# Two norms in a fused attention and mixture-of-experts kernel: x kept in SBUF, one norm's statistics taken in groups at the start, the other's root by Newton steps on VectorE

### What is the reference?

```python
# x (64, 64, 256), ctx (64, 64, 64), float32; 32 query heads, 8 key heads, D = 8
x = x + attention(layernorm(x), ctx, ctx)          # softmax over 64 context positions
h = layernorm(x).reshape(4096, 256)
probs = softmax(h @ gate_w)                        # 32 experts
w, sel = top_k(probs, 8); w = w / sum(w)
# each token goes to its 8 experts (a capacity of 2048 a expert), in the order of its number
g, u = xg @ w_gate[e], xg @ w_up[e]                # 256 -> 96
y = (silu(g) * u) @ w_down[e]                      # 96 -> 256
x = x + sum over its experts of w * y
layernorm(x) = (x - mean(x)) / sqrt(var(x) + 1e-5) # over the 256 columns
```

### Which lines change?

All of x is loaded straight into the SBUF tile `x1`, in six groups of tiles; the loads of x per frame into `x_q` and `x_r` are gone, and the attention's output is added to `x1` in place. The first norm's statistics and roots are computed for a group of tiles at a time in the first frames, with one GpSimd power a group. The second norm's root is found on VectorE from a bit-pattern start and three Newton steps. GpSimd's frame holds only scatters, all 8 in a row. The line number in a row (`row_named`) is written right after the slots. The two constant loads are issued by ScalarE.

```diff
+GROUPS = ((0, 1), (1, 4), (4, 8), (8, 16), (16, 24), (24, 32))
+NEWTON = 3
...
+            load_x(0)
             frame(Step(-2, 1, 2))
+            load_x(1)
             frame(Step(-1, 0, 2))
+            load_x(2)
+            load_x(3)
             frame(Step(-1, 1, 2))
+            load_x(4)
+            load_x(5)
...
         def _(pool):
+            for g, (first, end) in enumerate(GROUPS):
+                pool.wait_ge(var1_made, g + 1)
+                pool.tensor_tensor(rstd1[:, first:end], var_eps1[:, first:end], half[:, first:end],
+                                   ALU.pow).then_inc(rstd1_made, 1)
...
-                    send(u, 0, sent_first)
-                if lo < hi:
-                    pool.wait_ge(var_made, t.n + 3)
...
-                    pool.tensor_tensor(rstd[:, lo:hi], var_eps[:, lo:hi], half[:, lo:hi],
-                                       ALU.pow).then_inc(rstd_made, 1)
-                if s.at(-4).within(NT):
-                    send(s.at(-4), sent_first, K)
+                    send(u, 0, K)
...
         def _(dve):
+                def first_norms(g):
+                    first, end = GROUPS[g]
+                    dve.wait_ge(x_in[g], 16)
+                    for i in range(first, end):
+                        dve.bn_stats(stats1[:, i, :], x1[:, i * E:(i + 1) * E]).then_inc(stats1_made, 1)
+                    dve.wait_ge(stats1_made, end)
+                    for i in range(first, end):
+                        dve.bn_aggr(mean_var1[:, i, :], stats1[:, i, :]).then_inc(aggr1, 1)
+                    dve.wait_ge(aggr1, end)
+                    dve.tensor_scalar(var_eps1[:, first:end], mean_var1[:, first:end, 1], EPS, None,
+                                      ALU.add).then_inc(var1_made, 1)
+                    dve.wait_ge(rstd1_made, g + 1)
+                    dve.scalar_tensor_tensor(out=shift1[:, first:end], in0=mean_var1[:, first:end, 0], scalar=-1.0,
+                                             in1=rstd1[:, first:end], op0=ALU.mult, op1=ALU.mult
+                                             ).then_inc(shift1_made, 1)
+                if isinstance(t.n, int) and t.n == -2:
+                    first_norms(0)
...
-                    dve.bn_stats(stats[:, 1, :], x_q[k][:, :]).then_inc(stats1, 1)
...
-                    dve.bn_aggr(mean_var[:, 1, :], stats[:, 1, :]).then_inc(aggr1, 1)
...
-                    dve.tensor_scalar(var_eps[:, lo:hi], mean_var[:, lo:hi, 1], EPS, None,
-                                      ALU.add).then_inc(var_made, 1)
+                if rear.within(NT):
+                    steps = 3 + 2 * NEWTON
+                    done_steps = rear.n * steps
+                    dve.wait_ge(aggr2, rear.n + 1)
+                    dve.tensor_scalar(var_eps2[:, :], mean_var2[:, 1:2], EPS, None, ALU.add).then_inc(root_step, 1)
+                    dve.tensor_scalar(neg_half[:, :], mean_var2[:, 1:2], EPS, -0.5, ALU.add,
+                                      ALU.mult).then_inc(root_step, 1)
+                    dve.wait_ge(root_step, done_steps + 1)
+                    dve.tensor_scalar(root[0][:, :].bitcast(I32), var_eps2[:, :].bitcast(I32), -0.5, ROOT0, ALU.mult,
+                                      ALU.add).then_inc(root_step, 1)
+                    for i in range(NEWTON):
+                        if i == NEWTON - 1 and due(rear.n):
+                            dve.wait_ge(row_normed, rear.n)
+                        dve.wait_ge(root_step, done_steps + 3 + 2 * i)
+                        dve.scalar_tensor_tensor(out=excess[:, :], in0=root[i][:, :], scalar=neg_half[:, 0:1],
+                                                 in1=root[i][:, :], op0=ALU.mult, op1=ALU.mult
+                                                 ).then_inc(root_step, 1)
+                        dve.wait_ge(root_step, done_steps + 4 + 2 * i)
+                        dve.scalar_tensor_tensor(out=root[i + 1][:, :], in0=excess[:, :], scalar=1.5,
+                                                 in1=root[i][:, :], op0=ALU.add, op1=ALU.mult
+                                                 ).then_inc(root_step, 1)
+                    dve.wait_ge(root_step, done_steps + steps)
+                    dve.scalar_tensor_tensor(out=shift2[:, :], in0=mean_var2[:, 0:1], scalar=-1.0,
+                                             in1=root[NEWTON][:, :], op0=ALU.mult, op1=ALU.mult
+                                             ).then_inc(shift2_made, 1)
                 if placed_t.within(NT):
...
                     dve.tensor_scalar(slot[k.r][:, :], row[k.r][:, KEYS:KEYS + K], -1.0, float(KEY0), ALU.mult,
                                       ALU.add).then_inc(slots_made, 1)
+                    dve.tensor_scalar(row[k.r][:, ROW - 1:ROW], row[k.r][:, ROW - 1:ROW],
+                                      float(4 * P * K), None, ALU.add).then_inc(row_named, 1)
                 if front.within(NT):
                     keys_low(0)
                     keys_low(1)
                 if t.within(NT):
                     unit_max(1)
-                if lo < hi:
...
-                    dve.scalar_tensor_tensor(out=shift[:, lo:hi], in0=mean_var[:, lo:hi, 0], scalar=-1.0,
-                                             in1=rstd[:, lo:hi], op0=ALU.mult, op1=ALU.mult).then_inc(shift_made, 1)
                 if t.within(NT):
                     unit_sub(1)
...
-                    dve.tensor_scalar(row[k.r][:, ROW - 1:ROW], row[k.r][:, ROW - 1:ROW],
-                                      float(4 * P * K), None, ALU.add).then_inc(row_named, 1)
...
+                if isinstance(t.n, int) and t.n + 3 < len(GROUPS):
+                    first_norms(t.n + 3)
```

More of the change, by code:

```diff
@@ L43 @@
 EPS = 1e-5
+ROOT0 = float(0x5F3759DF)
+NEWTON = 3
+GROUPS = ((0, 1), (1, 4), (4, 8), (8, 16), (16, 24), (24, 32))
 SCALE = float(D) ** -0.5
@@ L119, in run_frames, with group_of @@
         frame(Step(n // ring, n % ring, ring))
+def group_of(tile):
+    return next(g for g, (first, end) in enumerate(GROUPS) if first <= tile < end)
 def due(value):
     return not isinstance(value, int) or value > 0
-def at_most(value, most):
-    return min(value, most) if isinstance(value, int) else value
 def load_values(nc, engine, values, most):
@@ L191, in build @@
         sb = allocate(phase_a)
-        x_q = [sb(f"x_q{i}", [P, E]) for i in range(2)]
-        x_r = [sb(f"x_r{i}", [P, E]) for i in range(2)]
         ctx_t = [sb(f"ctx_t{i}", [P, KV * D]) for i in range(2)]
@@ L206, in build @@
         att = sb("att", [P, E])
[L207 to L212, removed]
+        stats1 = sb("stats1", [P, NT, 6])
+        mean_var1 = sb("mean_var1", [P, NT, 2])
+        var_eps1 = sb("var_eps1", [P, NT])
+        half = sb("half", [P, NT])
+        rstd1 = sb("rstd1", [P, NT])
+        shift1 = sb("shift1", [P, NT])
+        stats2 = sb("stats2", [P, 6])
+        mean_var2 = sb("mean_var2", [P, 2])
+        var_eps2 = sb("var_eps2", [P, 1])
+        neg_half = sb("neg_half", [P, 1])
+        root = [sb(f"root{i}", [P, 1]) for i in range(NEWTON + 1)]
+        excess = sb("excess", [P, 1])
+        shift2 = sb("shift2", [P, 1])
         x2_t = sb("x2_t", [P, 2, P])
@@ L319, in build @@
         weights_in = sem("weights_in")
-        x_q_in = sems("x_q_in", 2)
-        x_r_in = sems("x_r_in", 2)
+        x_in = sems("x_in", len(GROUPS))
         ctx_in_s = sems("ctx_in_s", 2)
@@ L336, in build @@
         attended = sems("attended", 2)
-        stats1 = sem("stats1")
-        stats2 = sem("stats2")
+        stats1_made = sem("stats1_made")
         aggr1 = sem("aggr1")
+        var1_made = sem("var1_made")
+        rstd1_made = sem("rstd1_made")
+        shift1_made = sem("shift1_made")
+        stats2_made = sem("stats2_made")
         aggr2 = sem("aggr2")
-        var_made = sem("var_made")
-        rstd_made = sem("rstd_made")
-        shift_made = sem("shift_made")
+        root_step = sem("root_step")
+        shift2_made = sem("shift2_made")
         inv_made = sem("inv_made")
@@ L408, in _, with load_x @@
         def _(sp):
-            sp.dma_start(con[:, :], const).then_inc(consts_in, 16)
-            sp.dma_start(gw[:, :, :], gate_w.rearrange("(c p) e -> p c e", p=P)).then_inc(consts_in, 16)
+            def load_x(g):
+                first, end = GROUPS[g]
+                sp.dma_start(x1[:, first * E:end * E].rearrange("p (i e) -> p i e", e=E),
+                             xf[first * P:end * P, :].rearrange("(i p) e -> p i e", p=P)).then_inc(x_in[g], 16)
             def load_weights(e):
@@ L423, in load_front @@
                 k = t.r
-                if due(t.n - 1):
-                    sp.wait_ge(q_normed, t.n - 1)
-                sp.dma_start(x_q[k][:, :], xf[bass.ds(t.n * P, P), :]).then_inc(x_q_in[k], 16)
                 if due(t.n - 1):
@@ L447, in frame @@
                 if t.within(NT):
-                    if due(t.n - 1):
-                        sp.wait_ge(x1_made, t.n - 1)
```

(69 more changed lines are left out.)

### Where does the old version spend its time?

One profiled execution on the slowest core, in us unless ns is written; L12 is line 12 of the kernel. 1 busy time (PEld: TensorE's weight loads), 2 busy tenths in 40 slices (PEclk: granted clock), 3 DMA queues, 4 the chain that ended last, 5 costly groups with the idle time before them and its releaser, 6 DMA issues.

```text
span 999.9 us, 25313 instructions
## 1 busy us (share of the span) xinstructions
PE 762.5 (76%) x6318; PEld 700.5 (70%) x6319; DVE 591.9 (59%) x2350; ACT 518.4 (52%) x1155; POOL 602.7 (60%) x618
## 2 busy tenths in 40 slices
PE   4888988888987888421999999999999999960000
PEld 4877887887886877410999989898999999950000
DVE  4777777777777777440444444444444435427996
ACT  5667667667667666100555655555555555530000
POOL 1026667667667676772466667676766676763543
PEclk9989778779779789655999999999999999985555
DMA  4457767677777687368565666566666666619995
GB/s 123 139 168 236 234 234 240 228 229 239 234 233 239 230 259 245 115 168 221 168 198 179 203 190 197 178 200 189 196 188 197 188 183 195 197 31 423 421 421 236
DMA packets 142586, 214.70 MB, mean 215 GB/s; under 512 B 49058, under 2 KB 105644, under 8 KB 138416
## 3 DMA queue, kind: packets, MB, share of 16 engines
q1 hardware_dynamic: 109872, 134.79, 42.8%
q0 software_dynamic: 26112, 72.53, 20.2%
q10 hardware_dynamic: 6528, 6.63, 2.2%
HBM read 98.61 MB, written 119.44 MB: 218 GB/s over the span
## 4 chain that ended last, share of the span: by engine, by line
PE 41%; DMA 9%; DVE 3%; issue 2%; ACTq 1%; POOL 1%; SPq 0%; ACT 0%; POOLq 0%; DVEq 0%
PE psum L1153 19%; PE psum L1163 12%; DMA part<-parts 7%; PE psum L1142 6%; PE psum L1171 3%; DMA table<-pad_row 2%; ACTq L668 1%; DVE part L1005 1%; DVE part L1001 1%; DVE total L1011 0%; POOL table L515 0%; DMA rows<-table 0%; ACTq L135 0%; POOL parts L553 0%; PE psum L1107 0%
## 5 line engine op out<-in xcount | busy, mean ns | idle before, releaser
L553 POOL DMA_INDIRECT parts<-y,targets x288 | 283.7, 985 | 155.8 <-issue 109.0
L515 POOL DMA_INDIRECT table<-row,slot x256 | 251.3, 982 | 88.1 <-issue 84.8
L1153 PE MATMUL psum<-w_gu,x_t 128*128 x1152 | 213.0, 328 | 0.0
L982 DVE SCALAR_TENSOR_TENSOR inner<-gated,weight,psum 128x96 f32<-128x96 f32 x288 | 77.5, 311 | 189.8 <-ACT gated L682 189.8
L1153 PEld LDWEIGHTS psum<-w_gu,x_t 128*128 128x128 f32 x1152 | 184.9, 191 | 0.3
L1163 PE MATMUL psum<-w_dn,h_t 96*128 x576 | 148.4, 379 | 1.9 <-ACT h_t L695 1.9
L690 ACT COPY y<-psum 128x512 f32<-128x512 f32 x144 | 84.4, 586 | 83.8 <-PE psum L1163 81.3
L1142 PE MATMUL psum<-con,rows 128*128 128x128 f32 x576 | 88.1, 276 | 35.2 <-DMA rows<-table 32.1
L1163 PEld LDWEIGHTS psum<-w_dn,h_t 96*128 96x128 f32 x576 | 105.3, 190 | 10.3 <-issue 2.4
L676 ACT COPY x_t<-psum 128x512 f32<-128x512 f32 x144 | 85.4, 593 | 47.0 <-PE psum L1142 46.5
L1032 PE MATMUL psum<-k_t,q_t 128*128 128x256 f32 x512 | 95.5, 341 | 0.0
(11 more groups left out here) (107 smaller groups left out, 1080.4 us busy)
## 6 DMA issues: line engine op xcount, KB each, us to landing
rows<-table SPq DMA_DIRECT2D x288, 148.5 KB
parts<-zeros SPq DMA_DIRECT2D x32, 1024.0 KB
part<-parts SPq DMA_DIRECT2D x32, 1024.0 KB, 14.0
parts<-y,targets POOLq DMA_INDIRECT x288, 2.4
x_q<-x SPq DMA_DIRECT2D x32, 128.0 KB
x_r<-x SPq DMA_DIRECT2D x32, 128.0 KB
table<-row,slot POOLq DMA_INDIRECT x256
out<-done ACTq DMA_DIRECT2D x8, 512.0 KB, 14.4
```

The lines of the kernel that those rows point to most:

```text
L515: pool.indirect_dma_start(out=table[:, :], out_offset=bass.IndirectOffsetOnAxis(ap=slot[u.r][:, k:k + 1], axis=0), in_=row[u.r][:, :], in_ ...
L553: pool.indirect_dma_start(out=parts[:, :], out_offset=bass.IndirectOffsetOnAxis(ap=targets[s.r][:, i:i + 1], axis=0), in_=y[s.slot(4)][:, ...
L1153: last = pe.matmul(gu_p[s.slot(2)][:, 2 * I * i:2 * I * (i + 1)], x_t[s.slot(2)][:, i, c, :], w_gu[:, c, bass.ds(at * (2 * I), 2 * I)], st ...
```

### How fast was the old version?

| what | value |
|---|---|
| time, median of 3 runs | 1000.72 us (999.33 to 1009.44) |
| the profiled execution's own time; its span | 1001.78 us; 999.9 us |
| busy: TensorE, VectorE, ScalarE, GpSimd | 762.5, 591.9, 518.4, 602.7 us |
| from 200 to 250 us: TensorE, VectorE, ScalarE, GpSimd busy | 42.44, 38.70, 33.91, 34.04 us of 50 |
| granted TensorE clock there; from 500 to 900 us | 0.84; 0.99 |
| 200 to 250 us: instructions of VectorE | 132, which is 33 a tile for four tiles |
| one tile from 210.66 us: key turn, first attend, row turn, next scores, logits (lines 1088, 1057, 1099, 1032, 1107) | 0.73, 1.11, 0.44, 1.20, 0.63 us |

### What was predicted before the run?

A loop of waits between VectorE and TensorE, neither full, was taken to set the pace. About +25 us for the tiles, +8 at the start and -8 at the end on 1000.7 gave 1025; predicted 1024 us, 8 in 10 between 1000 and 1042.

### Did it help?

The kernel now needs 9.4% more time.

The changed kernel took 1098.57 us (1095.59 to 1099.46, four runs), the kernel before 1002.71 us (four runs, with one more than in the table above): a ratio of 1.094, with a 95% interval from 1.088 to 1.101. It is 96 us slower; the profiled execution has a span of 1097.6 us against 999.9 us.

What follows compares the result with a forecast made beforehand.

Steps and rivals of the forecast that it cites:

- the keys' term: Attention and routing stage: key subtractions behind the chain come 1.7 us later, logits too; +0.7 to +1.2 us a tile, about +25 us.
- The removed first-norm work: VectorE, per tile: first norm's statistics, aggregate, shift and a wait go, about 0.47 us off the path.
- A slack of 0.3 to 0.5 us: TensorE, key turn to logits: 4.1 us of work at full clock against 4.4 us today absorbs only that much.
- The clock: TensorE: later keys delay the logits 1.2 us at full clock, 1.7 us at half clock, before the 0.47 us credit.
- The start: First frames: eight-tile groups of norms and their waits for GpSimd block VectorE, about +8 us.
- The end: Stage's tail: last tile's power, held behind scatters until 422.51, disappears and lines are named earlier; -8 us.
- The forecast's way to a faster kernel: TensorE's order absorbs later keys: 0.6 us a tile back, tail 8 us more, about 975 us; faster by over 1%: 0.13.

### Why the direction was right and the size was wrong

**The main cause.** The Newton chain was put on VectorE ahead of the two key subtractions, and TensorE's key turn waits for them, with its later groups behind it in order (key turn, first attend, row turn, next scores and logits from 234.11, 234.70, 235.75, 235.94 and 237.33 us). The keys came 1.93 us behind the variance instead of 0.15 us, the key turn's wait rose from 1.1 to 2.4 us a tile, and everything that TensorE has behind it moved back. Moving only these two subtractions ahead of the chain took the changed kernel from 1098.6 to 1040.5 us. Moving only them back in the old kernel, with nothing added, took it from 1002.8 to 1050.7 us. That is the cause from both sides: 48 to 58 of 96 us.

**The failed step is the size of the keys' term.** The forecast said that the keys, and with them the logits, come later in each tile, and put this at +0.7 to +1.2 us a tile, about +25 us in all. The mechanism held; the size did not. Over the 24 tiles of the loop the logits came 2.4 us later after `inv` on average (10.5 against 8.1 us). In the kernel whose loop was moved by 24 and 24 memsets, and so without standstills, a tile still took 14.6 us against 12.4 us: 2.1 us, or 51 us in 24 tiles. Three parts of the term were off.
- The removed first-norm work was credited with 0.47 us. From `inv` to the variance VectorE needed 2.63 us instead of 2.91 us (medians), so only 0.28 us came back: the taken-out operations had stood in gaps between dependent ones (the statistics now wait 0.18 us for the sum of x and attention).
- A slack of 0.3 to 0.5 us was assumed behind the key turn. The keys' end moved from 3.54 to 5.05 us after `inv` (medians), 1.5 us, and the best tiles went from 11.7 to 13.3 us, 1.6 us. In the best tiles nothing of it was absorbed.
- The clock was allowed for only as half speed in the added 1.2 us (1.7 us), not as a clock that the change itself lowers. From 150 to 350 us the granted clock fell from 0.83 to 0.72, and to 0.75 in the old kernel with only the keys late. From the keys' end to the logits the changed kernel took 6.07 us in 14 of 24 tiles, all but one of which had a mean clock of 0.58 to 0.63, and all of them 0.50 in this part itself (the other ten 0.65 to 0.79); before, no tile took over 5.4 us, and the mean rose from 4.56 to 5.45 us. In the old kernel with late keys the keys came 1.5 us later and a tile took 1.8 us longer (14.25 us against 12.44), and the difference lies in this same part (5.03 us against 4.56). The tile right behind each of the five standstills had a clock of 0.58 to 0.60, but the standstills are not all of it: without them (24 and 24 memsets) the clock from 150 to 350 us was still 0.74. Why the clock falls was not shown.

**A cost that the forecast did not have.** VectorE stood still for 3.9 to 4.9 us at the head of its loop, on each of the five jumps back to it, 22.4 us in all; the first of its six turns, entered from above, had none. It was most likely fetching instructions: each of the five standstills holds one packet of an instruction queue. With 24 small memsets ahead of the loop and 24 behind it the queue's packets from 50 to 500 us fell from 33 to 9 (12 in the kernel before the change, which has no such standstill), none of them between 150 and 350 us, the standstills were gone, and the time fell from 1098.6 to 1068.8 us. The change had grown the loop from 240 to 272 built instructions and the part ahead of it from 124 to 183. Of the gain of 30 us, 25 us lie between tile 4 and tile 28, where the standstills were, and the rest at the start and behind the last tile. Where the loop has to lie to stand still was not shown: by my estimate 8 memsets ahead of it instead of 24 should have kept the standstills, and that kernel had none and took 1074.4 us.

**What is left of the loop's loss.** With the keys early and the loop moved, the kernel still took 1025 us, 22 us over the kernel before. The start costs 16 us of it and the loop 13 us (13.0 us a tile instead of 12.4), and the tail gives 6 us back. With the chain replaced by the GpSimd power the kernel took 1003 us, with the same start and tail, 12.2 us a tile and 4 us less in the last four tiles. So the 22 us came back once the chain was gone, but that kernel also has the scatters in halves again, the keys just behind the variance, the shift behind the score maximum and no memsets, and these were not tried apart. VectorE is busy 10.7 us a tile with the chain instead of 9.7. The logits came no later than before (8.17 against 8.13 us after `inv`); the loss lies behind them.

**The start was undersized too.** Forecast were +8 us for groups of eight tiles' norms that hold VectorE up in the first frames; the fourth tile came 20.6 us late. With the keys ahead of the chain it was 14.2 us, and with the power on GpSimd 15.7 us, so 5 to 6 us of the 20.6 belong to the chain and the late keys again. The groups have about the size of the rest: one of eight takes 5.5 us of VectorE (from 66.32 to 71.82 us), 1.75 us of it waiting for GpSimd, and three of them stand ahead of the fourth tile, 16.5 us together. No run tried the groups alone.

**The end.** Forecast were -8 us. In the changed kernel 4.2 us came back behind the last tile, with the memsets added 7.4 us. In the kernel with the power on GpSimd it was 6.0 us: there four scatters stand ahead of the last power instead of eight, and it ran 3.4 us behind the last `inv` instead of 8.2 us, in keeping with the forecast's reason that scatters had held it back. How the gain divides between this and the earlier line number was not tried. With its faster loop (11.4 to 13.8 us a tile, 12.2 on average) this paid for the start: 1003.3 against 1002.6 us. So keeping x in SBUF together with the grouped norms is neither a gain nor a loss on the whole, and a power on GpSimd in every frame cost nearly nothing.

**The forecast's way to a faster kernel**, that TensorE's order would absorb later keys and give 0.6 us a tile back, did not come about in any run with late keys.

### What carries over to other kernels?

An operation's own time said little here: ask what stands behind it on its engine, and whether another engine already waits for that. Here a chain of ten steps of about 0.2 us belonged behind the two subtractions that TensorE was waiting for, and a row of the waits in the kernel before (TensorE's key turn on the keys, 14.8 us in 14 waits) showed it beforehand. Before an engine is relieved, see whether it is late at all; GpSimd's power was ready 1.0 us after the variance (210.99 and 209.97 us) and ran beside VectorE's score maximum. After a hardware loop has grown, look for idle time marked "issue" at its head and for packets of the instruction queue during the loop: here 48 idle instructions around the loop were worth 30 us.

### What did the runs show of the hardware that was not expected?

- VectorE's loop of 272 built instructions stood still for 3.9 to 4.9 us at each of its five jumps back, and not at all with 8 or 24 one-element instructions ahead of it. The kernel before has idle time marked "issue" as well, in the loop of its expert stage: 18.8 us on `weights` and 11.9 us on `weight` from 560 to 1000 us, with 29 packets of the instruction queue from 600 us on. In the kernel with 24 and 24 memsets they were 2.3 us on `weights`, with 3 packets. They cost little there: the stretch behind the last tile's `inv` took 581.3 and 579.6 us in the two kernels with the chain and this idle time (33.8 and 32.8 us), and 578.1 to 579.5 us in the three with the memsets.
- A chain of dependent one-column operations on VectorE went at 0.18 to 0.26 us a step (231.83, 232.01, 232.27, 232.46 us), though each took 0.15 to 0.22 us: three Newton steps are 1.35 us, longer than a whole score maximum of 1024 columns (1.22 us).
- A delay in front of TensorE, which was busy 170 of 200 us, cost more than itself. With the keys late in the old kernel they came 1.5 us later and the tiles were 1.8 us longer, with the granted clock at 0.75 instead of 0.83.
